# Value products of attention for three key tiles at a time, three slots behind the scores

**Trace summary.** One profiled execution on the slowest core, in us unless ns is written; L12 is line 12 of the kernel. 1 busy time (PEld: TensorE's weight loads), 2 busy tenths in 40 slices (PEclk: granted clock), 3 DMA queues, 4 the chain that ended last, 5 costly groups with the idle time before them and its releaser, 6 DMA issues. The chain is left out here.

```text
span 1919.3 us, 29231 instructions; the slowest of 8 cores (1901.9 to 1919.3 us)
## 1 busy us (share of the span) xinstructions
PE 1826.3 (95%) x10734; PEld 1268.9 (66%) x10734; DVE 1421.5 (74%) x1684; ACT 719.7 (38%) x1364; POOL 228.6 (12%) x383
## 2 busy tenths in 40 slices
PE   4899999989989999999999999999999999999987
PEld 3788888889955565565656566556566664565667
DVE  6733434469868898899979988999889996665633
ACT  1423222100034344444444444444444444554431
POOL 0000000000011112111221212122211111111000
PEclk9899999989999999999999999999999999999988
DMA  6356576735355636444553447354644437532103
GB/s 189 100 170 190 157 211 178 197 87 149 102 125 124 139 93 161 106 115 102 120 135 97 112 100 174 83 125 101 139 114 122 97 85 171 125 84 66 45 20 114
DMA packets 189749, 236.23 MB, mean 123 GB/s; under 512 B 28359, under 2 KB 172639, under 8 KB 189307
## 3 DMA queue, kind: packets, MB, share of 16 engines
q1 hardware_dynamic: 155889, 187.77, 38.1%
q0 software_dynamic: 15104, 34.48, 7.0%
q10 hardware_dynamic: 18615, 12.12, 2.4%
HBM read 166.00 MB, written 68.27 MB: 122 GB/s over the span
## 5 line engine op out<-in xcount | busy, mean ns | idle before, releaser
L1656 ACT ACTIVATE attend_prob<-attend_s 128x480 f32<-128x480 f32 (+1 forms) x1080 | 540.0, 553 | 630.1 <-PE attend_s L1575 623.9
L1698 DVE TENSOR_REDUCE attend_part_max<-attend_guest 128x1 f32<-128x768 f32 x540 | 507.5, 950 | 111.6 <-PE attend_guest L1464 110.5
L1730 DVE TENSOR_TENSOR attend_prob_sum<-attend_prob_sum,attend_prob 128x960 f32<-128x960 f32 (+1 forms) x480 | 541.0, 1127 | 31.5 <-ACT attend_prob L1656 28.2
L1543 PE MATMUL attend_sum<-attend_prob,space 128*64 128x480 f32 (+1 forms) x2160 | 479.7, 565 | 0.0
L1574 PE MATMUL attend_s<-space 128*128 128x480 f32 (+1 forms) x1080 | 416.8, 386 | 32.4 <-DMA space<-row_logits_scratch 18.0
L1575 PE MATMUL attend_s<-space 113*128 113x480 f32 x864 | 330.7, 383 | 0.0
L1464 PEld LDWEIGHTS attend_guest<-ka,qa 128*128 128x128 f32 x1080 | 183.9, 190 | 177.7 <-issue 104.4
L1464 PE MATMUL attend_guest<-ka,qa 128*128 128x384 f32 x1080 | 298.7, 364 | 0.0
L1543 PEld LDWEIGHTS attend_sum<-attend_prob,space 128*64 128x64 f32 x2160 | 134.3, 137 | 220.3 <-issue 138.1
L1574 PEld LDWEIGHTS attend_s<-space 128*128 128x128 f32 x1080 | 204.4, 189 | 105.0 <-issue 38.3
L764 PE MATMUL prepare_product<-space,prepare_w_split 128*128 128x480 f32 (+1 forms) x1008 | 231.3, 386 | 7.8 <-DVE space L970 4.2
(11 more groups left out here) (150 smaller groups left out, 1214.2 us busy)
## 6 DMA issues: line engine op xcount, KB each, us to landing
space<-k_split_scratch SPq DMA_DIRECT2D x108, 192.0 KB, 4.4
space<-row_logits_scratch SPq DMA_DIRECT2D x600, 30.0 KB
space<-q_split_scratch SPq DMA_DIRECT2D x48, 360.0 KB
q_split_scratch<-prepare_qk_split SPq DMA_DIRECT2D x24, 480.0 KB, 4.8
k_split_scratch<-prepare_qk_split SPq DMA_DIRECT2D x48, 240.0 KB, 4.2
space<-q_split_scratch SPq DMA_DIRECT2D x48, 240.0 KB
row_logits_scratch<-prepare_row_split SPq DMA_DIRECT2D x36, 288.0 KB, 4.6
column_logits_scratch<-prepare_column_split SPq DMA_DIRECT2D x36, 288.0 KB, 4.8
```

The source lines that it names most:

```text
L1543: mm = nc.tensor.matmul(psO[s * D:(s + 1) * D, 0:QN[c]], v[:, v_tile(t), s * D:(s + 1) * D], prob[:, (n * SLOTS + m) % NPB, s, 0:QN[c]], s ...
L1656: nc.scalar.activation(prob[:, (n * SLOTS + m) % NPB, s, 0:QN[c]], psS[(2 * m + s) % NSB][:, 0:QN[c]], ACT.Exp).then_inc(exped, 1)
L1698: nc.vector.tensor_reduce(part_max[:, half, t, j:j + 1], psG[g][:, :, 0:HN], mybir.AxisListType.XY, ALU.max).then_inc(guest_read, 1)
L1730: nc.vector.tensor_tensor(sums, sums, prob[:, buf, :, 0:QN[c]], ALU.add).then_inc(added, 1)
```

**Timings so far.**

| | before |
|---|---|
| median of 3 runs | 1926.22 us (1916.83 to 1928.74) |
| profiled execution, its own time | 1921.05 us |
| its span (slowest core) | 1919.3 us |
| TensorE busy in the span | 1826.3 us (95%) |
| VectorE busy in the span | 1421.5 us (74%) |
| ScalarE busy in the span | 719.7 us (38%) |
| 820 to 1020 us: TensorE, VectorE, ScalarE busy | 196.11, 176.21, 90.77 us of 200 |

**Computes.**

```python
def _L0_conv_ref(x, qkv_w, qkv_b, proj_w, proj_b, rel_pos_h, rel_pos_w):
    ...
    attn = jnp.einsum('bqc,bkc->bqk', q * scale, k)
    ...
    rel_h = jnp.einsum('bhwc,hkc->bhwk', r_q, Rh)
    rel_w = jnp.einsum('bhwc,wkc->bhwk', r_q, Rw)
    attn = (attn.reshape(B * nh, h, w, h, w) + rel_h[:, :, :, :, None] + rel_w[:, :, :, None, :]).reshape(B * nh, S, S)
    attn = jax.nn.softmax(attn, axis=-1)
    out = (attn @ v).reshape(B, nh, h, w, hd)
    ...
    return out @ proj_w + proj_b
...
x = x + _L0_conv_ref(_gn(x), L0_conv_qkv_w, L0_conv_qkv_b, L0_conv_proj_w, L0_conv_proj_b, L0_conv_rel_pos_h, L0_conv_rel_pos_w)
x = x + _L1_conv_ref(_gn(x), L1_conv_w1, L1_conv_b1, L1_conv_w2, L1_conv_b2)
```

**Change tried.** In the first five pairs a run of value products covers three slots instead of two, and it is made three slots later: at every third slot, for the slots six to four before it. Eight probability buffers hold what waits, four of them in space that is used otherwise in the last pair, which keeps four buffers and runs of two. At the turn to the last pair six slots are made up. The copy of a chunk's result moves from its first slot to its fourth, values get a semaphore of their own, and their load for the next pair is issued later. The diff, cut to its core:

```diff
-NPB = 4
+NPB = 8
+NPL = 4
 NSB = 3
-WB = 2
+WB, WB_LAST = 3, 2
+LAG = WB
+TURN = LAST * QC * KT
+
+def prob_buffer(slot):
+    return slot % NPB if slot < TURN else slot % NPL
+
+def buffer_before(slot):
+    return max((at for at in range(max(slot - NPB, 0), slot) if prob_buffer(at) == prob_buffer(slot)), default=None)
+
+def weigh_due(slot):
+    if slot < TURN:
+        return range(max(slot - LAG - WB, 0), max(slot - LAG, 0)) if slot % WB == 0 else range(0)
+    if slot == TURN:
+        return range(slot - LAG - WB, slot)
+    return range(slot - WB_LAST, slot) if slot % WB_LAST == 0 else range(0)
...
-        prob = sb("prob", [P, NPB, 2, QMAX])
+        prob_kept = sb("prob", [P, NPL, 2, QMAX])
...
+            prob_more = sb("prob_more", [P, NPB - NPL, 2, QMAX])
...
-                            if t == 8:
+                            if t == 8 + KL - 1:
                                 sp.wait_ge(weighed, n * SLOTS + (QC - 1) * KT + KG * IG)
                             load_kv(sp, n + 1, 0, t - 8)
...
+                    if c == 0 and t % (KG * IG) == 0:
+                        pe.wait_ge(v_loaded[t // (KG * IG)], (n + 1) * 16)
...
-                        slot = n * SLOTS + m
-                        if slot and slot % WB == 0:
-                            for due in range(slot - WB, slot):
-                                weigh(due)
+                        for due in weigh_due(n * SLOTS + m):
+                            weigh(due)
...
-                            if s == 0:
-                                act.wait_ge(weighed, max(n * SLOTS + m - NPB + 1, 0))
-                                act.wait_ge(added, max(n * SLOTS + m - NPB + 1, 0))
+                            if s == 0 and buffer_before(n * SLOTS + m) is not None:
+                                act.wait_ge(weighed, buffer_before(n * SLOTS + m) + 1)
+                                act.wait_ge(added, buffer_before(n * SLOTS + m) + 1)
+                            if n * SLOTS + m == NPL and s == 0:
+                                for half in range(2):
+                                    act.wait_ge(shared.first_max_stored[half], 32)
...
-                        if t == 0 and n * QC + c:
+                        if n == LAST and t == 0:
                             copy_out(n * QC + c - 1)
...
+                        if n < LAST and t == LAG and n * QC + c:
+                            copy_out(n * QC + c - 1)
```

More of the change, by code:

```diff
@@ L352, in __init__ @@
         self.kv_loaded = [sem(f"kv_loaded{g}") for g in range(3)]
+        self.v_loaded = [sem(f"v_loaded{g}") for g in range(3)]
         self.max_loaded = [sem(f"max_loaded{i}") for i in range(2)]
@@ L427, in load_kv @@
                          self.vD[n].rearrange("p (j i) d -> p j i d", j=KG)[:, :, g * IG:(g + 1) * IG]
-                         ).then_inc(self.kv_loaded[g], 16)
+                         ).then_inc(self.v_loaded[g], 16)
 def prepare(nc, x_d, qkv_w, qk_bias, qkv_b, ident_d, ind_d, indT_d, rev_d, hot_max_d,
@@ L1127, in attend @@
         ones_set = sem("ones_set")
-        q_loaded, kv_loaded, max_loaded = shared.q_loaded, shared.kv_loaded, shared.max_loaded
+        q_loaded, kv_loaded, v_loaded, max_loaded = shared.q_loaded, shared.kv_loaded, shared.v_loaded, shared.max_loaded
         rows_loaded = [sem(f"rows_loaded{j}") for j in range(KG)]
@@ L1181, in tile_bank, with prob_of @@
             return bank[0:TT, 0:CO]
+        def prob_of(slot):
+            b = prob_buffer(slot)
+            return prob_kept[:, b] if b < NPL else prob_more[:, b - NPL]
         def load_ka(eng, n, s, j):
@@ L1203, in load_projection @@
                         sp.wait_ge(unit_done, LAST * UNITS)
+                        sp.wait_ge(weighed, LAST * SLOTS)
+                        sp.wait_ge(added, LAST * SLOTS)
                         sp.dma_start(wraw, proj_w.rearrange("(t p) n -> p t n", p=P)).then_inc(w_loaded, 16)
@@ L1543, in weigh @@
                         mm = nc.tensor.matmul(psO[s * D:(s + 1) * D, 0:QN[c]], v[:, v_tile(t), s * D:(s + 1) * D],
-                                              prob[:, (n * SLOTS + m) % NPB, s, 0:QN[c]], start=t == 0, stop=t == KT - 1)
+                                              prob_of(slot)[:, s, 0:QN[c]], start=t == 0, stop=t == KT - 1)
                     mm.then_inc(weighed, 1)
@@ L1562, in pair @@
                         if c == 0 and t % (KG * IG) == 0:
-                            pe.wait_ge(kv_loaded[t // (KG * IG)], (n + 1) * (KL * 16))
+                            pe.wait_ge(kv_loaded[t // (KG * IG)], (n + 1) * ((KL - 1) * 16))
                         i, j = t // KG, t % KG
@@ L1588, in _ @@
                     pair(n)
-                for due in range(NP * SLOTS - WB, NP * SLOTS):
+                for due in range(NP * SLOTS - WB_LAST, NP * SLOTS):
                     weigh(due)
@@ L1651, in pair @@
                             act.wait_ge(scores, n * (2 * SLOTS) + 2 * m + s + 1)
-                            if s == 0:
-                                act.wait_ge(weighed, max(n * SLOTS + m - NPB + 1, 0))
-                                act.wait_ge(added, max(n * SLOTS + m - NPB + 1, 0))
-                            nc.scalar.activation(prob[:, (n * SLOTS + m) % NPB, s, 0:QN[c]], psS[(2 * m + s) % NSB][:, 0:QN[c]],
+                            if s == 0 and buffer_before(n * SLOTS + m) is not None:
[4 more added lines that the diff above has]
+                                    act.wait_ge(shared.first_max_stored[half], 32)
+                            nc.scalar.activation(prob_of(n * SLOTS + m)[:, s, 0:QN[c]], psS[(2 * m + s) % NSB][:, 0:QN[c]],
                                                  ACT.Exp).then_inc(exped, 1)
@@ L1715, in add @@
                     c, t = m // KT, m % KT
-                    chunk, buf = n * QC + c, (n * SLOTS + m) % NPB
+                    chunk, slot = n * QC + c, n * SLOTS + m
                     if t == 0:
@@ L1724, in add @@
                             dve.wait_ge(summed, chunk - 1)
-                        nc.vector.tensor_tensor(sums, prob[:, (buf - 1) % NPB, :, 0:QN[c]], prob[:, buf, :, 0:QN[c]],
+                        nc.vector.tensor_tensor(sums, prob_of(slot - 1)[:, :, 0:QN[c]], prob_of(slot)[:, :, 0:QN[c]],
                                                 ALU.add).then_inc(added, 2)
@@ L1729, in add @@
                         dve.wait_ge(added, n * SLOTS + m)
-                        nc.vector.tensor_tensor(sums, sums, prob[:, buf, :, 0:QN[c]], ALU.add).then_inc(added, 1)
+                        nc.vector.tensor_tensor(sums, sums, prob_of(slot)[:, :, 0:QN[c]], ALU.add).then_inc(added, 1)
                 def invert(chunk):
```

**Outcome.** Slower: a run takes 1.4% more time than it did.

| | before | after |
|---|---|---|
| median of the device time | 1926.54 us | 1950.09 us |
| after to before, 95% interval | | 1.0135 [1.0114, 1.0157] |
| profiled execution, its own time | 1921.05 us | 1948.71 us |
| its span (slowest core) | 1919.3 us | 1946.9 us |
| from the start to attention (mean of 8 cores, as the lines below) | 535.6 us | 536.5 us |

The kernel is slower by 1.35%. The last four lines are read from the starts of the score matmuls in the traces of all cores. Pairs 2 to 5 hold 25.8 us of the loss. Pair 1 and the rest largely offset each other, because value products of four slots (about 0.78 us each) now fall behind the turn from one pair to the next.

A forecast was written before the change was run, and what follows sets the result against it. TensorE, closely followed by VectorE, was taken to bound pairs 1 to 5. 25 us saved on runs against 26 us of bank waits, with a few microseconds from slack in the addition, gave 1921 us, range 1900 to 1937.

The forecast's parts named there:

- Price of a run: Fixed cost on TensorE per run of value products: 0.33 us each, 25 us less for 75 fewer runs.
- the gain of 5 us: Pair 1's part of the 25 us less on TensorE; its double units fall on run slots and cost nothing.
- a bank wait would give the gain back: Where a slot behind a run has two units, the unit ahead of the next run waits about 0.55 us.
- Its size, 26 us: Bank waits in pairs 2 to 5: 56 x 0.55 = 31 us, about a sixth less for chunks' first slots.
- gain and loss nearly cancel: Whole kernel: 25 us less on TensorE against 26 us of bank waits; 1921 us predicted.
- slack in the addition: In VectorE's addition: slack that was to leave a gain of a few microseconds.
- the strongest way to slower: Every double unit waits 0.8 us for its bank, giving 1942 us; slower by over 1% had chance 0.11.

**Why the prediction was wrong.**

The main cause: where a slot behind a run has two units, a run of three slots makes the unit ahead of the next run wait for one of only two banks, because VectorE idles during the run and then reads two units with an addition between them. In pairs 2 to 5 units started 36 us late in all (each unit's first matmul, beyond its usual distance from the matmul ahead), against 0 us before, and these pairs took 859.6 us instead of 833.8. With runs of two and the rest of the change kept, except that the lag went from three slots to two, they took 831.4 us and no unit was late. With the long runs kept, but two units only in the slots of runs, they took 827.9 us, and 3.5 us of lateness were left.

- **Price of a run: right for pairs 2 to 5.** The prediction took 0.33 us as what one run costs beyond its slots. In the traces, mean of pairs 2 to 5, a run of two lasts 1.71 us to the start of the unit behind it and one of three 2.49 us; so a slot is 0.78 us and 0.15 us is fixed. About 0.09 us is lost going in (0.30 us from the last score matmul to the run, 0.21 to a unit), where the prediction had taken 0.07 without a row, and 0.10 us in the unit behind (0.46 us against 0.36): 0.34 us, or 20 us for 60 fewer runs. The Trainium skill (TensorEngine Tiling (Array Packing), section Tiling Modes) says that a change of tiling mode drains TensorE. The trace agrees as far as it goes: runs use 128 x 64 weights between matmuls of 128 x 128, and the weight load of the unit behind a run starts only with the unit, after 0.76 us without one.
- **Pair 1: the gain of 5 us did not come.** Pair 1 is 3.2 us shorter, but four slots' value products, 3.1 us, have moved out of it. Scores there start later than before by 5 us in all, counted over the distances from the matmul ahead. The traces name the loads of row logits: from 535 to 756 us scores waited for them 12.8 us on core 3 and 13.4 us on core 1, against 8.7 and 9.3 us before (loads for all chunks but the last). Why these come later was not tried.
- **That a bank wait would give the gain back: right, in place and in kind.** Two thirds of the slots with two units were expected to make the next unit late, in slots behind a run. That is where the late units stand, and moving the second units away took 31.7 us from pairs 2 to 5. The order of VectorE is a part of it: with the run's addition moved ahead of the unit the pairs took 837.3 us. In the kernel before, the same move left them at 834.1 us. The Trainium skill (PSUM — Partial Sum Buffer, section Engine vs sequencer instructions) calls VectorE's queue strictly first in, first out; the trace agrees: VectorE is idle 0.84 us ahead of a unit's read while the addition behind that read waits its turn, and with the order changed that addition begins before the run is over.
- **Its size, 26 us: the step that failed.** The prediction took about 47 late units at 0.55 us each, and left the sums of chunks and the transpositions of maxima at nothing. Measured were 54.5 late units and 36 us. Of these, 42.5 are the plain case, at 0.62 us: VectorE's second read was counted as over after 0.87 us, when its next operation starts, but its row is 0.95 us long, and in the trace of the change the waiting unit starts 3.60 us after the first unit behind the run, not 3.47. In 8 more a sum takes a bank behind the second unit, at 0.85 us. The last 4 stand behind a transposition, at 0.57 us: it takes one of the two banks as a second unit does.
- **Switches that came back: left out as well.** In the kernel before, 20 sums and 8 transpositions ran straight into a run. With the change all 20 sums and 4 of the transpositions are followed by a unit, so a switch back from weights of 64 columns or fewer to full-width ones (128 x 128) is paid there too. From the distances in the traces this is 0.28 us for a sum and 0.44 us for such a transposition, some 7 us. With the sums alone moved back to slots of runs, pairs 2 to 5 took 6.3 us less; 6 us less lateness and 4.2 us of new waits leave 4.5 us for the 20 sums. Both figures are worked out, not measured alone.
- **So "gain and loss nearly cancel" fell.** For pairs 2 to 5 it is -20 + 36 + 7, and about 2 us more in the second matmuls of the 22.5 units late behind scores (0.28 us behind the first, against 0.18 where the unit is on time): 25 of 25.8 us. No run shows the few microseconds that were to come from slack in the addition. The 1942 us given as the strongest way to slower was too low as well, as it knew only the slots with two units.

Without its bank waits the change is still no faster: with second units only in the slots of runs it came to 1.0002 [0.9971, 1.0033] of the kernel before, and pairs 2 to 5 took 5.9 us less. Of the 20 us, some 7 us still went to the switches, 3.5 us to lateness, and 5 us to waits for row logits from memory: score matmuls that started more than 0.42 us behind the one ahead lost 15.4 us against 10.3 us before (distance less 0.21 us, mean of the cores).

**What to carry to other kernels.**

When one engine's work is batched to save switches, count what its partner can do during the batch: with two banks between them, a longer batch becomes idle time there and then a wait back, even though the partner is not the busier engine. Walk through one period by the trace's durations for each arrangement of the irregular items, and count everything that takes a bank, not only the common kind. If a batch must be long, put the extra items directly ahead of it: here that alone took 32 us from pairs 2 to 5.

**What was not expected.**

A sum of 64-column products costs more or less by what follows it: in the kernel before, a run behind it started 0.38 us after the sum's last matmul, while with the change a unit behind it started after 0.81 us, of which 0.34 us is lateness. And with runs of three the waits for row logits grew as the bank waits shrank (7.6 us with the change, 13.0 us with the second units moved, 17.8 us with the sums moved too, for the last chunk's block on the slowest core), although the loads are the same; the cause was not tried.
